# A graph-attention and expert kernel: rows gathered per group of 256 edges, softmax weights multiplied into the one-hots

## The edit

- A gather now serves a group, not a unit: 416 x 2 gathers in place of 464 x 2. Units that share a group read the same slot of `g`; every engine looks up a unit's group (`gcnt`, `gslot`), and GpSimd the last unit of the group that used the slot before (`uend`), from small tables loaded into registers. Indices come from `src_d` in DRAM. Edge 2p + k of a group now lies on partition p.
- The weights are multiplied into the one-hot (`wh`, heads 1 to 3: two on VectorE, one on ScalarE) in place of the gathered rows; head 0 alone still scales the rows, on ScalarE, into `first`.
- The rows in `xp_d` carry a column of ones behind each head (4 x 129 = 516 floats), so that a head's matmul gives the sum of its weights too. The matmuls of a unit are eight of 129 or 134 columns in place of two of 512 and two of 9, and the accumulator has 526 columns per tile, added in two parts (268 and 258).
- The tables are made in `project_nodes` and `unit_rows`; `finish_nodes` reads the new layout.

```diff
+CA = HD + 6 + HD + 1
+AW = CA + 2 * (HD + 1)
+RW = H * (HD + 1)
+HEAD_AT = (0, HD + 6, CA, CA + HD + 1)
...
-        xp_d = dram("xp_d", [NP, D])
+        xp_d = dram("xp_d", [NP, RW])
...
-                            nc.vector.tensor_copy(xp[:, j], psX[:, j % 2]).then_inc(xp_ready[j], 1)
+                            nc.vector.tensor_copy(xp[:, j, :, 0:HD], psX[:, j % 2].rearrange("p (h o) -> p h o", h=H)).then_inc(xp_ready[j], 1)
...
+                                dve.wait_ge(keys, 5)
+                                nc.vector.tensor_scalar_add(gf[:, 1], gf[:, 1], 1.0).then_inc(ends_ready, 1)
+                                dve.wait_ge(ends_ready, 1)
+                                nc.vector.tensor_tensor(gf[:, 0], gf[:, 0], gf[:, 1], ALU.add).then_inc(ends_ready, 1)
+                                dve.wait_ge(ends_ready, 2)
+                                nc.vector.tensor_copy(uend[:], gf[:, 0]).then_inc(ends_ready, 1)
+                                dve.wait_ge(ends_ready, 3)
...
+                        dve.wait_ge(unit_iota, 1)
+                        for n, (to, of) in enumerate(((uidxf[:], uidx[:]), (tilef[:], trow0[:]))):
+                            nc.vector.tensor_copy(to, of).then_inc(group_steps, 1)
+                        dve.wait_ge(group_steps, 2)
+                        nc.vector.tensor_tensor(uidxf[:], uidxf[:], tilef[:], ALU.subtract).then_inc(group_steps, 1)
+                        dve.wait_ge(group_steps, 3)
+                        nc.vector.tensor_scalar_add(tilef[:], uidxf[:], 1.0).then_inc(group_steps, 1)
+                        nc.vector.tensor_copy(uidx[:], uidxf[:]).then_inc(group_steps, 1)
+                        dve.wait_ge(group_steps, 5)
+                        nc.vector.tensor_copy(gcnt[:], tilef[:]).then_inc(group_steps, 1)
+                        nc.vector.tensor_scalar(gslot[:], uidx[:], 7, None, ALU.bitwise_and).then_inc(group_steps, 1)
+                        dve.wait_ge(group_steps, 7)
...
+                                edges_of = slice(k, None, 2) if turns else slice(k * P, (k + 1) * P)
+                                last = nc.tensor.transpose(pt[:, n % 2, q * CP:(q + 1) * CP], rows[:, q, edges_of],
...
         def aggregate():
-            S, LAG = 8, 3
+            S, LAG, RING, WB = 8, 3, 8, 4
             UT = 2
+            IN_RANGE = "a unit's tile is its index less its group, and a group's last unit its index and its last tile"
             with ExitStack() as c:
                 ix = sb(c, "ix", [P, S, UT], I32)
-                g = sb(c, "g", [P, S, UT, H, HD])
-                x9 = sb(c, "x9", [P, S, UT, 9])
-                dl = sb(c, "dl", [P, S, UT])
-                onehot = sb(c, "onehot", [P, S, UT, P])
+                g = sb(c, "g", [P, RING, UT, H, HD + 1])
+                d4 = sb(c, "d4", [P, WB, UT, 4])
+                first = sb(c, "first", [P, WB, UT, HD + 6])
+                onehot = sb(c, "onehot", [P, WB, UT, P])
+                wh = sb(c, "wh", [P, WB, UT, H - 1, P])
                 nodei = sb(c, "nodei", [P, P], I32)
                 nodef = sb(c, "nodef", [P, P])
-                psO = ps(c, "psO", [P, 4, D])
-                psS = ps(c, "psS", [P, 4, D])
+                psO = ps(c, "psO", [P, 4, 2, D])
                 acc_zero, node_iota, node_row, passed = sem("acc_zero"), sem("node_iota"), sem("node_row"), sem("passedE")
-                ix_in, g_in = sems("ix_in", S), sems("g_in", S * UT)
-                weights_in, onehot_ready = sems("weights_in", S), sems("onehot_ready", S)
-                scaled_act, scaled_dve, summed, added = sems("scaled_act", S), sems("scaled_dve", S), sems("summed", S), sems("added", S)
+                ix_in, g_in, arrived = sems("ix_in", S), sems("g_in", RING * UT), sem("arrived")
+                columns_in, onehot_ready, heads_dve, heads_act = sem("columns_in"), sem("onehot_ready"), sem("heads_dve"), sem("heads_act")
+                summed, added, passed_act = sem("summed"), sem("added"), sem("passed_act")
 
                 def tiles(n, s):
                     return bass.ds(n * (S * UT) + s * UT, UT)
+
+                def after(eng, semaphore, n, s, back, each=1):
+
+                    if not isinstance(n, int):
+                        eng.wait_ge(semaphore, (n * S + (s + 1 - back)) * each)
+                    elif n * S + s >= back:
+                        eng.wait_ge(semaphore, (n * S + s + 1 - back) * each)
+
+                def values(eng, table, at, count, least, most, waited=False):
+                    return nc.values_load_multi_w_load_instructions(
+                        table[0:1, bass.ds(at, count)], [eng.engine], min_val=least, max_val=most,
+                        skip_runtime_bounds_check_because=None if waited else IN_RANGE)[1]
+
+                def windowed(eng, table, least, most, waited=False):
+
+                    kept = []
+
+                    def value(n, s):
+                        if isinstance(n, int):
+                            return values(eng, table, n * S + s, 1, least, most, waited)[0]
+                        if s == 0:
+                            kept[:] = values(eng, table, n * S, S, least, most, waited)
+                        return kept[s]
+                    return value
 
                 with nc.Block() as block:
                     @block.sync
                     def _(sp):
                         def indices(n, s):
+                            sp.dma_start(ix[:, s], src_d[bass.ds(n * S + s, 1), :].rearrange("a (p k) -> p (a k)", k=UT)).then_inc(ix_in[s], 16)
+
+                        def arrive(n, s):
                             for k in range(UT):
-                                reused(sp, g_in[s * UT + k], n * 16, n)
-                            sp.dma_start(ix[:, s], srcE[:, tiles(n, s)]).then_inc(ix_in[s], 16)
-                        pipeline(sp, S, U, [(0, indices)])
+                                sp.wait_ge(g_in[s * UT + k], n * 16 + 16)
+                            sp.sem_inc(arrived, 1)
+                        pipeline(sp, S, NG, [(0, indices), (5, arrive)])
 
                     @block.gpsimd
                     def _(pool):
                         nc.gpsimd.iota(nodei[:], [[1, P]], base=0, channel_multiplier=0).then_inc(node_iota, 1)
+                        kept = []
 
                         def gather(n, s):
                             pool.wait_ge(ix_in[s], n * 16 + 16)
-                            reused(pool, summed[s], n, n)
+                            if not isinstance(n, int):
+                                if s == 0:
+                                    kept[:] = values(pool, uend, n * S - RING, S, 1, U, True)
+                                pool.wait_ge(summed, kept[s])
+                            elif n:
+                                pool.wait_ge(summed, values(pool, uend, n * S + s - RING, 1, 1, U, True)[0])
                             pool.sem_inc(passed, 1)
                             for k in range(UT):
                                 pool.indirect_dma_start(g[:, s, k].rearrange("p h o -> p (h o)"), None, xp_d,
                                                         bass.IndirectOffsetOnAxis(ap=ix[:, s, k:k + 1], axis=0)
                                                         ).then_inc(g_in[s * UT + k], 16)
-                        pipeline(pool, S, U, [(0, gather)])
+                        pipeline(pool, S, NG, [(0, gather)])
 
                     @block.vector
                     def _(dve):
-                        nc.vector.memset(accs[:], 0.0).then_inc(acc_zero, 1)
                         nc.vector.memset(acc[:, 0:1], 0.0).then_inc(acc_zero, 1)
                         dve.wait_ge(node_iota, 1)
                         nc.vector.tensor_copy(nodef[:], nodei[:]).then_inc(node_row, 1)
                         dve.wait_ge(node_row, 1)
-                        dve.wait_ge(acc_zero, 2)
-                        assert KEPT[0] <= 2 * S
+                        dve.wait_ge(acc_zero, 1)
+
                         def zero(n, s):
 
                             if isinstance(n, int) and n < 2:
                                 u = n * S + s
-                                tiles_of = slice(u + 1, u + 2) if u + 1 < KEPT[0] else slice(*KEPT[1:])
-                                nc.vector.memset(acc[:, tiles_of], 0.0).then_inc(acc_zero, 1)
-                            if isinstance(n, int) and n == 1 and s == S - 1:
-                                dve.wait_ge(acc_zero, 2 + 2 * S)
+                                if u + 1 < 2 * S:
+                                    nc.vector.memset(acc[:, u + 1:u + 2], 0.0).then_inc(acc_zero, 1)
+                                else:
+                                    nc.vector.memset(acc_flat[:, col:col + NC * GE], 0.0).then_inc(acc_zero, 1)
+                                    dve.wait_ge(acc_zero, 1 + 2 * S)
 
                         def weights(n, s):
-                            reused(dve, summed[s], n, n)
```

(150 more changed lines are left out.)

62 lines of the change are left out of this document (31 added, 31 removed).

## What the kernel has to compute

```python
xp = einsum('ni,hio->hno', x, Wh)                  # 4 heads of 128
e = a_src[:, src] + a_dst[:, dst]                  # logits per edge and head
e = where(e > 0, e, 0.2 * e)
alpha = vmap(lambda l: segment_softmax(l, dst, N))(e)   # ex / (sum of ex + 1e-16)
msgs = xp[:, src]
out_h = vmap(lambda a, m: segment_sum(a[:, None] * m, dst, num_segments=N))(alpha, msgs)
h = transpose(out_h + bias_h, (1, 0, 2)).reshape(N, 512)
y = layernorm(h @ W_out.T + b_out) * gamma + beta
```

## Baseline

| | |
|---|---|
| Median of 3 runs | 3383.32 us |
| Span of the profiled execution | 3376.6 us |
| First to last gather of the aggregation | 901.4 to 2074.0 us |
| Busy from 1260 to 1800 us (540 us): TensorE, VectorE, ScalarE, GpSimd | 486.92, 484.32, 294.29, 409.89 us |
| Granted TensorE clock, DMA share, bytes moved in that stretch | 1.00, 0.76, 208 GB/s |

### One profiled run, no edit

One profiled execution on the slowest core, in us unless ns is written; L12 is line 12 of the kernel. 1 busy time (PEld: TensorE's weight loads), 2 busy tenths in 40 slices (PEclk: granted clock), 3 DMA queues, 4 the chain that ended last, 5 costly groups with the idle time before them and its releaser, 6 DMA issues. The chain is left out here.

```text
span 3376.6 us, 53332 instructions
## 1 busy us (share of the span) xinstructions
PE 2564.4 (76%) x11413; PEld 1607.4 (48%) x11414; DVE 2397.2 (71%) x7176; ACT 1430.6 (42%) x3022; POOL 1978.5 (59%) x2075
## 2 busy tenths in 40 slices
PE   6975666650499999989999896999776658999960
PEld 2435555540255555555555553455454436666640
DVE  5867999997898888888998887899641112334544
ACT  0116888830355555555555553566421112222210
POOL 5865777740377777777777774788533222223435
PEclk9996777775699999999999999999887879999985
DMA  3433444411277777777777776455467876546868
GB/s 110 133 103 109 113 113 116 117 35 1 63 207 207 208 208 208 208 208 207 207 208 207 208 208 186 159 207 209 155 171 153 152 128 196 186 129 188 257 204 283
DMA packets 383990, 563.53 MB, mean 167 GB/s; under 512 B 185139, under 2 KB 198931, under 8 KB 383922
## 3 DMA queue, kind: packets, MB, share of 16 engines
q0 software_dynamic: 106464, 300.15, 31.7%
q1 hardware_dynamic: 226100, 182.03, 21.2%
q10 hardware_dynamic: 51378, 80.82, 7.0%
HBM read 454.91 MB, written 107.96 MB: 167 GB/s over the span
## 5 line engine op out<-in xcount | busy, mean ns | idle before, releaser
L872 PE MATMUL psO<-g,onehot 128*128 128x512 f32 x1856 | 1014.1, 634 | 121.3 <-DVE g L824 75.8
L788 POOL DMA_INDIRECT g<-xp_d,ix x928 | 891.1, 960 | 284.7 <-issue 198.0
L860 ACT ACTIVATE g<-g,x 128x128 f32<-128x128 f32 x1856 | 637.7, 394 | 557.2 <-DVE dl L814 329.5
L874 PEld LDWEIGHTS psS<-x,onehot 128*128 128x128 f32 x1856 | 353.8, 191 | 445.8 <-issue 445.8
L824 DVE TENSOR_SCALAR g<-g,x 128x128 f32<-128x128 f32 x1856 | 462.4, 309 | 80.6 <-DMA g<-xp_d,ix 72.1
L495 POOL DMA_INDIRECT gs<-as_d,ixC x348 | 331.5, 953 | 111.6 <-issue 105.8
L556 PE MATMUL psV<-t,loT 128*128 128x196 bf16 x1740 | 251.8, 322 | 166.6 <-DVE sel L526 146.2
L872 PEld LDWEIGHTS psO<-g,onehot 128*128 128x128 f32 x1856 | 280.1, 191 | 144.8 <-issue 123.7
L849 DVE TENSOR_TENSOR acc<-acc,psO 128x512 f32 x464 | 314.2, 677 | 28.2 <-issue 26.5
L556 PEld LDWEIGHTS psV<-t,loT 128*128 128x128 bf16 x1740 | 207.3, 127 | 201.3 <-DVE sel L526 166.5
L1489 POOL DMA_INDIRECT xr<-xl_d,ixH x112 | 106.0, 946 | 301.1 <-issue 159.5
(11 more groups left out here) (255 smaller groups left out, 3901.5 us busy)
## 6 DMA issues: line engine op xcount, KB each, us to landing
dlb<-dlb_d SPq DMA_DIRECT2D x58, 512.0 KB
y_d<-yH ACTq DMA_DIRECT2D x112, 256.0 KB, 2.2
rec<-z_d SPq DMA_DIRECT2D x89, 256.0 KB, 6.3
lob<-lob_d SPq DMA_DIRECT2D x58, 320.0 KB
g<-xp_d,ix POOLq DMA_INDIRECT x928, 3.7
xp_d<-xp ACTq DMA_DIRECT2D x49, 256.0 KB
xpF<-xp_d SPq DMA_DIRECT2D x49, 256.0 KB, 2.7
xl_d<-xlF SPq DMA_DIRECT2D x49, 256.0 KB, 2.0
```

What stands on the lines that cost most here:

```text
L788: pool.indirect_dma_start(g[:, s, k].rearrange("p h o -> p (h o)"), None, xp_d, bass.IndirectOffsetOnAxis(ap=ix[:, s, k:k + 1], axis=0)).t ...
L860: nc.scalar.activation(g[:, s, k, h], g[:, s, k, h], ACT.Copy, scale=x9[:, s, k, h:h + 1]).then_inc(scaled_act[s], 1)
L872: nc.tensor.matmul(psO[:, s % 4], onehot[:, s, k], g[:, s, k].rearrange("p h o -> p (h o)"), start=(k == 0), stop=(k == UT - 1))
L874: last = nc.tensor.matmul(psS[:, s % 4, 0:9], onehot[:, s, k], x9[:, s, k], start=(k == 0), stop=(k == UT - 1))
```

## On the chip

Faster: a run takes 1.6% less time than it did.

The changed kernel takes 3334.02 us (median of 4 runs, 3329.42 to 3337.85), 50 us less than the kernel before beside it (3383.98 us, median of 4). The ratio of the two is 0.984, with a 95% interval of 0.9817 to 0.9862, so the gain is 1.4 to 1.8%. The forecast was 3298 us: 85 us or 2.5%.

What follows compares the result with a forecast made beforehand. GpSimd's gathers were taken to bound the aggregation. From 3383 us, 121 less for 96 fewer gathers, plus 31 for register loads and 5 elsewhere, gave 3298 us, between 3260 and 3350.

Steps and rivals of the forecast that it cites:

- GpSimd bounds the stage: Aggregation: GpSimd issuing the gathers sets the time, 2 x 1.264 = 2.53 us a unit, falling to 2.27 us.
- The other engines stay below the new pace: Aggregation, per unit: VectorE about 2.0 us, TensorE about 1.9 us, ScalarE four activations; none binds at 2.27 us.
- A gather costs 1.26 us whatever goes on: Aggregation: 1.26 us is GpSimd's own price per gather, whatever the payload; 96 fewer gathers save 121 us.
- 31 us for register loads on GpSimd: Aggregation: GpSimd loads eight register values per eight groups before going on; 0.6 us on each of 52 rounds, 31 us.
- 5 us elsewhere: Outside the gathers: extra planning steps, wider rows and strided transposes may cost 5 us.
- The strongest way to a slower kernel: Aggregation: 2064-byte rows split or misaligned in DMA queues, 2.9 us a group, stage about 1220 us, kernel 3430; slower 0.08.

## Looking back

### Why the prediction came out right, and which steps were off

The kernel was forecast 85 us faster, at 3298 us between 3260 and 3350; it became 50 us faster, at 3334.02 us. **The main cause of the gain is the number of gathers**: GpSimd issues them one behind the other and bounds the aggregation, and 96 fewer at 1.265 us each are 121 us. Adding 104 gathers that nobody reads made the changed kernel 125 us slower in one execution (1.20 us each), which shows that their number still sets the time. What the change gave back is 44 us in slower gathers and 26 us in the routing stage. The way the gain arises was forecast rightly; that the time landed so near is partly luck, since a cost that never came covered for most of one that was not foreseen.

- **GpSimd bounds the stage: right.** It was read from an even pace of 1.26 us in two stages with quite different rows (2048 and 16 bytes), 0.96 us busy and 0.30 idle. The forecast put all of this idle time down to issue; the profile does so for 198.0 of 284.7 us and names the load of the indices for 84.8, but the idle time is 0.307 us a gather in every variant, so the price stands. After the change TensorE waits for ScalarE, ScalarE for gathered rows (310.8 us from 910 to 1995 us), and the idle time before the gathers is their own issue in 212.1 of 255.6 us.
- **The other engines stay below the new pace: right, and well sized.** A unit is a pair of an edge group and a node tile. VectorE was forecast at 2.0 us a unit (with 268 columns in an addition that has 263, which changes nothing here); where it ran without a pause, the one-hots of successive units start at 1499.80, 1501.83 and 1503.85 us. TensorE's 16 passes of a unit were forecast at 1.9 us; their weight loads run from 1500.16 to 1502.04 us. The stage needs 1095.2 / 464 = 2.36 us a unit.
- **A gather costs 1.26 us whatever goes on: wrong.** This is the step that failed, and it is worth 0.053 x 832 = 44 us. Its price depends on what VectorE runs when it starts: all 106 slow gathers of 228 (0.97 us or more) began while VectorE ran an operation with two SBUF inputs, and each ended 0.81 to 0.84 us after that operation ended. In the changed kernel the mean gather took 1013 ns instead of 960, because the one-hots and the weighted one-hots had become tensor_tensor operations with both inputs in SBUF. With as many elements written by tensor_scalar, one SBUF tensor and a scalar per partition, the mean was 953 ns, the pace 1.258 us, and the kernel took 3265 us. With the two-input form put into the old kernel its gathers took 1002 ns and it became 41 us slower, at 3421 us, with a less busy VectorE. The forecast had sized each VectorE operation by its elements and never asked which operands it reads. The Trainium skill, "SBUF — State Buffer", section "SBUF: two separate sides", states this rule: VectorE and GpSimd share a pair of SBUF ports, and a VectorE operation with two SBUF inputs can block a GpSimd operation that reads SBUF. The traces agree for the two-input form: a gather reads its indices from SBUF, and gathers begun while VectorE made the weighted one-hots took 1.17 us in the median and up to 1.45, instead of 0.95. The same section of the Trainium skill warns that VectorE operations in a two-port performance mode starve the descriptors of transfers that GpSimd issues; no run here shows that, as gathers beside tensor_scalar and small copies stay at 953 to 960 ns.
- **31 us for register loads on GpSimd, 0.6 us for each of 52 rounds: wrong, no such cost shows.** The idle time before a gather was 0.307 us both before and after, and with one-input operations the changed kernel gathered at 1.258 us, register loads included, against 1.265 before. That error hid two thirds of the one above: 31 us expected and not met, 44 us met and not expected.
- **5 us elsewhere: wrong, it was about 30.** 26.2 us of it lie in the routing stage, whose code is unchanged. Wider projected rows make their scratch tensor 100,352 bytes longer, and by the order of allocation every scratch tensor behind it moves in HBM; the addresses themselves are in no trace. Only lengthening that tensor in the old kernel cost 0.43% [0.26, 0.60], about 15 us, with routing at 368 us instead of 346. With the wide tensor allocated last and all others as before, the changed kernel took 3300 us, 0.9765 of the kernel before instead of 0.984 (about 25 us less), and routing 344.5 us. What in the addresses does it stays open; only TensorE's longer waits for the node rows of this stage are seen (113.5 us before, 140.2 after, 109.9 with the tensors put back). One profile with moved tensors had routing at 351.9 us and one with unmoved tensors at 356.8, so place need not be all of it.
- **The strongest way to a slower kernel, rows of 2064 bytes that split in the DMA queues and make them the limit: not borne out.** The old kernel with such rows gathered at 1.260 us each, and the DMA share of the stage stayed 0.76 after the change.

The terms as measured, between the profiled executions: -121 for fewer gathers, +44 for slower ones, +26 for routing, +3 before the first gather and +1 over the rest, together -47 us.

### What to carry to other kernels

Where GpSimd issues the gathers and bounds a stage, count gathers, and look at the form of VectorE's operations beside them: prefer a scalar per partition, or an input from PSUM, to two inputs in SBUF, even if VectorE then works longer. A mean that rises while the median stays is the sign of it; look at what the other engine runs when the slow ones start, and whether they end a fixed time after it. And when a change alters the size of a scratch tensor, compare every later stage, since its own code need not change for its time to do so (here 346.3 to 372.5 us).

### What the runs showed of the hardware beyond that

- A gather of 128 rows costs GpSimd 0.95 us and 0.30 us before the next, for 16, 2048 or 2064 bytes a row. A two-input VectorE operation holds it up only if it runs at the gather's start and ends more than about 0.14 us later; the gather then ends 0.81 to 0.84 us after the operation, so the cost is set by when the operation ends, up to 0.5 us here (1.45 us instead of 0.95). Two-input operations that begin during a gather leave it at 0.95 us.
- With the scratch tensors allocated after it moved by 100,352 bytes, a stage of DMA loads took 352 to 375 us in five profiles, against 345 to 357 in three without the move.
